# A setup written in another order, three quantisation passes on another engine, and a new table of start times

## The chip, the core and the metric

The kernel runs on one core of one Trainium2 chip. The metric is device time in microseconds (us), the median over runs. A core has engines that work beside one another and wait for each other by semaphores: TensorE (PE) for matrix products and transposes, with its weight loads apart (PEld); VectorE (DVE); ScalarE (ACT); GpSimd (POOL); SyncE (SP), which here only issues transfers (DMAs). Each engine takes its own instructions strictly in their order.

## The reference

Eight sequences of 512 rows of 256 numbers go through a network of two layers. Cut to its steps, with the shapes that matter:

```python
def reference(x, cond_64, ...):                     # x (8, 512, 256)
    y = moe(x, cond_64, ...)                        # router of 8 experts, top 2, and a shared pair
    w = quantise_int4(L0_ffn_kernel)                # scale = max|w| / 7, round, clip
    x = x + (y @ w + bias + (y @ a) @ b)            # layer 0
    c = attention(x, ...)                           # 16 heads of 64, one key head, 512 keys + null key
    #   sim = 8 * l2norm(q) @ l2norm(k) + rel_pos_bias; causal; softmax; @ v; @ Wout; layer norm
    #   rel_pos_bias: h = silu(ln(pos @ w0 + b0)); h = silu(ln(h @ w1 + b1)); h = h @ w2 + b2
    gate = fp4(c) @ fp4(w_gate).T                   # FP4: blocks of 16, scale = max / 6
    up = fp4(c) @ fp4(w_up).T                       # 704 wide
    return x + fp4(silu(gate) * up) @ fp4(w_down).T
```

The matrix after the experts is linear, so the kernel multiplies it into the experts' down weights once: `down_w[e] = down_w[e] @ (w + a @ b)`, for 10 experts (the 8 and the shared pair).

## The kernel before

The program has a setup, a barrier, and a main part. The setup (lines 888 to 1177) loads and prepares what all sequences share. The network for the positions gives 16 rows of 512 numbers, `rows` (L1145), kept in the storage of `xnT`. One DMA (L935) writes each of them 128 times to `bias_rows` in DRAM; from there 16 DMAs (L1302) read them back shifted as `toeplitz`, which every score of the attention needs. The setup also makes the int4 matrix with its low rank part, `ffn0_w` (L1138, in `kv`'s storage), and splits the experts' gate and up weights in a high and a low part (L961, L1121). The position network has two layers: the norm on VectorE (L1092 to L1114), SiLU and a copy on ScalarE (L955, L957), transposes and product on TensorE (L1021, L1029, L1033).

The main part runs sections, one after another on every engine without barriers: the first section does the experts and the first heads of sequence 0; then a section that turns while the ring of one sequence overlaps the next (the middle one six times); then the last ones. A step is a pair such as ("E", 3). Names used here: XT, XTr: x transposed and split (L1520, L1379, L1809); XB: the bias row added to x (L1325, on GpSimd); RT, RTr, RW: router (L1530, L1766 to L1803); E, Er: gate and up product of an expert and what VectorE and ScalarE make of it (L1544, L1392, L1821); D, Dr: its down product and the sum into x (L1557, L1838, L1844); LN, NT, KV, Q, Qs, QT: norm, its transposes, keys and values, queries (L1861, L1585, L1595, L1610, L1339, L1619); S: scores (L1641). Only in the first section there are WD, WM (`down_w` transposed and multiplied by `ffn0_w`, L1567 and L1576, five groups of two experts) with their copies WDr and WMr (L1374, L1481); WF, 27 passes on VectorE that quantise the three FP4 weights (nine steps of `fp4_step` for each, L746 to L761); and WT, WTr, which transpose the quantised weights (L1723, L1730, L1489 to L1494).

In what order each engine takes the steps is decided when the program is built: `schedule` puts the open step first that can start soonest by the rough durations in `parts` and by its start time in the table `WANTED`, a number for every step. Four banks of PSUM (`ring`) are handed out in TensorE's order; a unit of TensorE waits until its bank's last user has read it (`FREED_BY`).

## Time and profile before

| | |
|---|---|
| median of 3 runs | 1718.25 us (1715.99 to 1718.34) |
| the profiled execution's own time | 1718.08 us |
| its span in the trace | 1716.1 us |
| busy: PE, DVE, ACT, POOL | 1598.7, 1301.8, 867.4, 178.7 us |
| last instruction of the setup on VectorE | starts at 61.36 us |
| first transposes of the main part | 64.02 us |

### The profile page before, as it was taken

The page shows a single profiled execution, that of the slowest core. Times are in us where ns is not written, and L with a number is a line of the kernel's source. Part 1 is how long each engine was busy: PE and PEld are TensorE (multiplying, and loading weights), DVE is VectorE, ACT ScalarE, POOL GpSimd, SP SyncE. Part 2 cuts the span into 40 slices and gives each one's busy share as a digit, 9 for nine tenths or more (in the row PEclk, how much of TensorE's full clock was granted, in tenths as well). Part 3 has the DMA queues.
Part 4 walks back from the last instruction along what each step waited for, and adds up shares of the span by engine and source line. Part 5 has one row for each costly group of instructions (what it writes and reads, how often), then busy time and mean ns, then how long its engine had stood idle before and what let it go on. Part 6 is the DMA issues. An engine that isn't in the chain of part 4 may idle for free.

```text
span 1716.1 us, 29312 instructions
## 1 busy us (share of the span) xinstructions
PE 1598.7 (93%) x9328; PEld 1143.7 (67%) x9328; DVE 1301.8 (76%) x3768; ACT 867.4 (51%) x2428; POOL 178.7 (10%) x149
## 2 busy tenths in 40 slices
PE   3797999999999999999999999999999999999975
PEld 2574777677766776677766776677766776665653
DVE  4795677878777877877777877778777878777753
ACT  1314455546465545646456545645457454566640
POOL 2002010110002000110002000110011100010000
PEclk8797999999999999999999999999999999999987
DMA  7870000000000000000000000000000000000000
GB/s 193 124 146 13 1 4 5 2 15 4 4 4 16 1 4 6 3 17 4 4 4 16 1 5 4 5 17 4 4 4 16 1 4 5 4 4 4 4 4 6
DMA packets 24410, 29.53 MB, mean 17 GB/s; under 512 B 2814, under 2 KB 19238, under 8 KB 24262
## 3 DMA queue, kind: packets, MB, share of 16 engines
q1 hardware_dynamic: 23056, 25.96, 6.9%
q0 software_dynamic: 576, 1.71, 0.4%
q8 instruction: 78, 1.28, 0.3%
q14 instruction: 70, 0.57, 0.1%
q10 hardware_dynamic: 630, 0.01, 0.0%
HBM read 18.23 MB, written 9.44 MB: 16 GB/s over the span
## 4 chain that ended last, share of the span: by engine, by line
PE 83%; DVE 5%; issue 4%; ACT 3%; POOL 0%; DVEq 0%; POOLq 0%; ACTq 0%
PE ring L1544 13%; PE ring L1697 9%; PE scores L1641 9%; PE attn_out L1663 9%; PE probs_t L1651 8%; PE ring L1557 8%; PE ring L1610 6%; PE ring L1680 6%; PE ring L1713 5%; PE attn_out L1668 3%; PE ring L1619 2%; PE ring L1705 1%; ACT sb_late L1439 1%; PE ring L1595 1%; DVE sb_late L1936 1%
## 5 line engine op out<-in xcount | busy, mean ns | idle before, releaser
L1936 DVE CUSTOM_DVE_ANT_0 sb_late<-scores,sb_toeplitz,sb_null_s 128x512 f32<-128x512 f32 (+3 forms) x512 | 269.8, 547 | 98.6 <-PE scores L1641 53.7
L1439 ACT ACTIVATE sb_late<-probs_t 128x256 f32<-128x256 f32 (+3 forms) x479 | 209.4, 437 | 254.4 <-PE probs_t L1651 235.4
L1435 ACT ACTIVATE sb_late<-sb_late,sb_minus_max 128x512 f32<-128x512 f32 (+3 forms) x512 | 284.2, 557 | 89.0 <-DVE sb_minus_max L1936 85.1
L1651 PE MATMUL probs_t<-sb_ident,sb_late 128*128 128x128 f32 x1280 | 235.6, 283 | 28.5 <-ACT sb_late L1439 27.2
L1651 PEld LDWEIGHTS probs_t<-sb_ident,sb_late 128*128 128x128 f32 x1280 | 155.0, 142 | 108.4 <-issue 76.3
L1663 PE MATMUL attn_out<-sb_late,sb_values 128*64 128x256 f32 x1280 | 169.9, 395 | 3.9 <-ACT sb_late L1439 3.9
L1557 PE MATMUL ring<-sb_down_w,sb_hidT 128*128 128x256 f32 x640 | 155.4, 382 | 0.0
L1339 POOL TENSOR_TENSOR sb_qss<-sb_qss,sb_minus_half 128x16 f32<-128x16 f32 x32 | 93.3, 2914 | 494.6 <-DVE sb_qss L1904 494.6
L1557 PEld LDWEIGHTS ring<-sb_down_w,sb_hidT 128*128 128x128 f32 x640 | 115.5, 190 | 17.3 <-issue 2.1
L1610 PE MATMUL ring<-sb_wq_w,sb_xnT 128*128 128x512 f32 x256 | 123.8, 609 | 1.5 <-DVE sb_q_low L1922 1.5
L1663 PEld LDWEIGHTS attn_out<-sb_late,sb_values 128*64 128x64 f32 x1280 | 83.1, 138 | 58.8 <-issue 28.1
L1680 PE MATMUL ring<-sb_wout_w,sb_late 128*128 128x256 f32 x512 | 116.3, 380 | 0.0
L1641 PE MATMUL scores<-sb_k_high,sb_q_high 64*128 64x512 f32 (+3 forms) x512 | 112.1, 435 | 0.0
L1821 DVE TENSOR_TENSOR sb_hidT<-ring,sb_hidT 128x512 f32<-128x512 f32 x160 | 107.8, 681 | 3.9 <-PE ring L1544 2.7
L1680 PEld LDWEIGHTS ring<-sb_wout_w,sb_late 128*128 128x128 f32 x512 | 96.0, 190 | 12.6
L1844 DVE SCALAR_TENSOR_TENSOR sb_x_tok<-ring,sb_weights,sb_x_tok 128x256 f32<-128x256 f32 x224 | 95.4, 476 | 4.8 <-PE ring L1557 4.6
L1435 ACT ACTIVATION_READ_ACCUMULATOR sb_late<-sb_late,sb_minus_max 128x1 f32 x512 | 96.8, 189 | 0.0
L1713 PE MATMUL ring<-sb_fd_w,sb_late 128*128 128x256 f32 x384 | 92.6, 393 | 1.9 <-ACT sb_late L1475 1.8
L1392 ACT ACTIVATE sb_hidT<-ring 128x512 f32<-128x512 f32 x80 | 47.4, 592 | 91.1 <-PE ring L1544 90.1
L1697 PE MATMUL ring<-sb_fg_w,sb_late 128*128 128x352 f32 x256 | 90.9, 478 | 0.9 <-ACT sb_late L1463 0.8
L1641 PE MATMUL scores<-sb_mask_row,sb_mask_one 64*128 64x512 bf16 (+3 forms) x512 | 80.2, 310 | 7.5 <-DVE sb_minus_max L1936 7.4
L1697 PE MATMUL ring<-sb_fu_w,sb_late 128*128 128x352 f32 x256 | 86.8, 462 | 0.0
(240 smaller groups left out, 2957.4 us busy)
## 6 DMA issues: line engine op xcount, KB each, us to landing
bias_rows<-sb_xnT SPq DMA_DIRECT2D x1, 5120.0 KB, 54.0
sb_x_tok<-in_x_dram SPq DMA_DIRECT2D x8, 512.0 KB, 4.7
sb_toeplitz<-bias_rows SPq DMA_DIRECT2D x16, 256.0 KB, 5.1
out_dram<-sb_late SPq DMA_DIRECT2D x32, 128.0 KB, 1.7
sb_stage<-in_L_cond_w_gate_dram SPq DMA_DIRECT2D x2, 512.0 KB, 6.1
sb_wq_w<-in_L_cond_Wq_dram SPq DMA_DIRECT2D x1, 1024.0 KB
sb_wout_w<-in_L_cond_Wout_dram SPq DMA_DIRECT2D x8, 128.0 KB
sb_down_w<-in_L_cond_w_down_dram POOLq DMA_DIRECT2D x1, 1024.0 KB, 11.7
```

The lines of the kernel that those rows point to most:

```text
L1435: act.activation(prob[:, n % 3, 0:width], prob[:, n % 3, 0:width], ACT.Exp, scale=-1.0, bias=minus_max[:, n:n + 1], accum_out=row_sum[:, n ...
L1439: copy_probs(act, q, n, lambda out, in_: act.activation(out, in_, ACT.Copy))
L1544: mm = pe.matmul(w[:, :], a[:, c, e, :].bitcast(F32R), b[:, c, :].bitcast(F32R), start=(n == 0), stop=(n == len(steps) - 1))
L1557: mm = pe.matmul(w[:, k * D:(k + 1) * D], hidT[:, place(e) % HIDS, t * P:(t + 1) * P], down_w[:, e, :], start=True, stop=True)
L1610: mm = pe.matmul(w[:, :], xnT[:, c, t * P:(t + 1) * P], wq_w[:, c, half * 512:(half + 1) * 512], start=(c == 0), stop=(c == DC - 1))
L1641: mm = pe.matmul(scores[r][:, 0:width], a[rows, :], b[rows, 0:width], start=(n == 0), stop=(n == len(products) - 1), tile_position=(r * DH ...
L1651: mm = pe.transpose(probs_t[:, j * P:(j + 1) * P], prob[:, n % 3, j * P:(j + 1) * P], ident[:, :])
L1663: mm = pe.matmul(attn_out[r * DH:(r + 1) * DH, 0:2 * P], values[:, j, :], probT[:, (2 * i + r) % PAIRS, j, :, :].rearrange("p h t -> p (h ...
L1680: pe.matmul(w[:, 0:D], oT[:, j, :], wout_w[:, j, :], start=(j == 0), stop=False)
L1697: mm = pe.matmul(w[:, 0:HH], xqT[:, c, :], fw[:, c, at:at + HH], start=(c == 0), stop=(c == DC - 1))
L1713: mm = pe.matmul(w[:, 0:D], hT[:, k, :], fd_w[:, k, :], start=(k == 0), stop=(k == HK - 1))
L1936: dve.tensor_tensor_reduce(prob[:, n % 3, 0:width], scores[n % 2][:, 0:width], toeplitz[:, h, SEQ - width:SEQ], -1.0, null_s[:, t % 2, 1, ...
```

## The change

**The table.** All numbers of `WANTED` are new, and so the order in every section. Of `after`, which says what each step waits for: the first queries no longer follow the second product of keys and values, the queries' scaling (Qr) follows the keys' norm (KN), and the transposes of quantised weights (WT) needn't follow the last expert.

**WD and WM** leave the first section. The setup does the same 20 transposes and 20 products, between the two layers of the position network.

**Three of nine passes** of each FP4 weight (add, subtract, multiply; steps 6 to 8) go from VectorE to GpSimd, nine in all.

**The setup** orders its loads and steps anew. The first layer of the position network waits for three rows only. The null key's row, the int4 scale's maximum over partitions and the low rank product stand earlier. `down_w` is loaded by SP rather than GpSimd; `wout_w` comes last of the weights. The second layer's SiLU follows the five groups of `down_w`. The last product of the network is made for 128 partitions (eight copies of the 16 rows) at once, and eight DMAs, each from 16 partitions, store them; these now stand in the main part, behind the barrier.

The diff, cut (the table's two first numbers stand for all):

```diff
-        "WF": f"V{2 * F4H_TIMES[i % F4H]}", "WT": "T.45", "WTr": "A.53", "WD": "T.44", "WDr": "A.53", "WM": "T1.75", "WMr": "A.5",
+        "WF": f"G{F4G_TIMES[i % F4H]}" if i % F4H in F4G else f"V{2 * F4H_TIMES[i % F4H]}", "WT": "T.45", "WTr": "A.53",
...
 F4H, F4X = 9, 10
+F4G = (6, 7, 8)
+F4G_TIMES = (0, 0, 0, 0, 0, 0, 3.5, 3.5, 2.9)
...
-        "WT": [("WF", (min(i // 4, 2) + 1) * F4H - 1), ("D", 2 * EXPERTS[-1] + 1)] + ([("WT", i - 1)] if i else []),
...
+        "WT": [("WF", (min(i // 4, 2) + 1) * F4H - 1)] + ([("WT", i - 1)] if i else []),
...
-        "Q": [("NTr", 0), ("NTr", 1), ("KV", 1)] + ([("QT", i // 2 * 2 - 1)] if i > 3 else []),
-        "Qc": [("Q", i)], "Qe": [("Qc", 2 * i), ("Qc", 2 * i + 1)], "Qs": [("Qe", i)], "Qr": [("Qs", i), ("NL", (4 * i - 5) % (4 * TT))],
+        "Q": [("NTr", 0), ("NTr", 1)] + ([("QT", i // 2 * 2 - 1)] if i > 3 else []),
+        "Qc": [("Q", i)], "Qe": [("Qc", 2 * i), ("Qc", 2 * i + 1)], "Qs": [("Qe", i)], "Qr": [("Qs", i), ("KN", 0), ("NL", (4 * i - 5) % (4 * TT))],
...
-        "D": (6660, -19698, ...
+        "D": (-346398, 3819, ...
...
-        rows = xnT[0:H, :, :].rearrange("p c t -> p (c t)")[:, 0:SEQ + P]
+        rows = xnT[:, :, :].rearrange("p c t -> p (c t)")[:, 0:SEQ + P]
...
-                    for r, v in enumerate((w0[0, :], b0, g0, b1, g1)):
...
-                    sp.dma_start(n_w2[:, :, :], w2.rearrange("(c p) n -> p c n", p=P)).then_inc(ld_pos, 16)
-                    sp.dma_start(n_b2[:, :], b2.rearrange("(n o) -> n o", o=1)).then_inc(ld_pos, 16)
...
+                    for r, v in enumerate((w0[0, :], b0, g0)):
+                        pos_row(r, v, ld_pos)
...
+                    sp.dma_start(n_w1[:, :, :], w1.rearrange("(c p) n -> p c n", p=P)).then_inc(ld_w1, 16)
+                    sp.dma_start(down_w[:, 0:NE, :], w_down.rearrange("e m n -> m e n")).then_inc(ld_moe, 16)
+                    sp.dma_start(down_w[:, NE:NX, :], sw_down.rearrange("(e m) n -> m e n", m=M)).then_inc(ld_moe, 16)
+                    for r, v in ((3, b1), (4, g1)):
+                        pos_row(r, v, ld_w1)
...
-                        if n >= 2:
-                            sp.wait_ge(stage_low, n - 1)
...
+                    for n in range(2):
+                        expert_inputs(n)
+                    sp.dma_start(n_w2[:, :, :], w2.rearrange("(c p) n -> p c n", p=P)).then_inc(ld_w2, 16)
+                    sp.dma_start(wq_w[:, :, :], wq.rearrange("(c p) n -> p c n", p=P)).then_inc(ld_wq, 16)
+                    for n in range(2, 2 * DC):
+                        sp.wait_ge(stage_low, n - 1)
+                        expert_inputs(n)
+                    for r in range(2):
+                        for g in range(H // PG):
+                            rows_of = wout[(PG * g + 2 * r) * DH:(PG * g + 2 * r + 2) * DH, :]
+                            sp.dma_start(wout_w[r * DH:(r + 1) * DH, 2 * g:2 * g + 2, :],
+                                         rows_of.rearrange("(c d) n -> d c n", c=2)).then_inc(ld_wout, 16)
...
-                    sp.wait_ge(rows_ready, 1)
-                    sp.dma_start(bias_rows[:, :, :], rows[:, :].unsqueeze(1).broadcast_to([H, P, SEQ + P]))\
-                      .then_inc(rows_stored, 16)
-
...
+                    for r in range(COPIES):
+                        act.dma_start(n_b2[r * H:(r + 1) * H, :], b2.rearrange("(n o) -> n o", o=1)).then_inc(ld_b2, 16)
+
...
+                    def down_combined(g):
+                        act.wait_ge(down_made, g + 1)
+                        for k, e in enumerate(EXPERTS[g * WGRP:(g + 1) * WGRP]):
+                            a = act.activation(down_w[:, e, :], scores[g % 2][:, k * D:(k + 1) * D], ACT.Copy)
+                        a.then_inc(down_kept, 1)
+
+                    pos_hidden(0)
+                    down_transposed(0)
+                    high_part(0)
+                    high_part(1)
+                    down_transposed(1)
+                    down_combined(0)
+                    down_transposed(2)
+                    high_part(2)
+                    down_combined(1)
+                    down_transposed(3)
+                    high_part(3)
+                    down_combined(2)
+                    down_transposed(4)
+                    down_combined(3)
+                    down_combined(4)
+                    pos_hidden(1)
...
+                    pool.wait_ge(nss_ready, 1)
+                    pool.tensor_tensor(null_ss[:, 1:2], null_ss[:, 0:1], minus_half[0:1, 0:1], ALU.pow)\
+                        .then_inc(nrn_ready, 1)
                     pos_pow(0)
-                    pool.dma_start(down_w[:, 0:NE, :], w_down.rearrange("e m n -> m e n")).then_inc(ld_moe, 16)
-                    pool.dma_start(down_w[:, NE:NX, :], sw_down.rearrange("(e m) n -> m e n", m=M)).then_inc(ld_moe, 16)
+                    pool.wait_ge(kmax_part, 1)
+                    pool.partition_all_reduce(kmax[:, 1:2], kmax[:, 0:1], P, bass.bass_isa.ReduceOp.max)\
...
+                    pe.wait_ge(ld_moe, 32)
+                    down_transposes(0)
...
+                    pe.wait_ge(ffn0_ready, 1)
+                    down_transposes(1)
+                    down_products(0)
+                    for g in range(2, NX // WGRP):
+                        down_transposes(g)
+                        down_products(g - 1)
+                    down_products(NX // WGRP - 1)
+
+                    pe.wait_ge(down_copied, NX // WGRP)
+                    pos_transposes(1)
+                    pe.wait_ge(pos_copied, 2)
+                    pe.wait_ge(down_kept, NX // WGRP)
+                    pe.wait_ge(w2_spread, 1)
+                    for c in range(DC):
+                        mm = pe.matmul(scores[0][:, :], w2_wide[:, c, :], phT[:, c, :], start=(c == 0), stop=(c == DC - 1))
+                    mm.then_inc(pos_h, 1)
 
                     pe.wait_ge(nullv_ready, 1)
-                    pe.wait_ge(ld_null, 16 * 19)
+                    pe.wait_ge(ld_wout, 16 * 2 * (H // PG))
...
+                    dve.wait_ge(nrn_ready, 1)
+                    dve.scalar_tensor_tensor(out=null_rows[:, 1, :], in0=null_rows[:, 0, :], scalar=null_ss[:, 1:2],
...
                     dve.wait_ge(ld_kern, 48)
                     dve.tensor_reduce(kmax[:, 0:1], n_kern[:, :, :], AX.XY, ALU.max, apply_absolute_value=True)\
                        .then_inc(kmax_part, 1)
+                    pos_normalised(0)
...
-                    low_parts(range(0, DC))
-                    pos_layer(1)
-                    low_parts(range(DC, 2 * DC))
-                    dve.wait_ge(pos_h, 2)
-                    dve.wait_ge(cleared, CLEARED)
-                    dve.tensor_scalar(rows[:, 0:SEQ], scores[0][0:H, :], n_b2[:, 0:1], None, ALU.add)\
...
+                    low_part(0)
+                    low_part(1)
+
+                    dve.wait_ge(pos_h, 1)
+                    dve.wait_ge(pos_act, 1)
...
+                    pos_normalised(1)
+
+                    low_part(2)
+                    low_part(3)
                     dve.wait_ge(pe_null, 1)
+                    dve.wait_ge(ld_wq, 16)
...
+                    dve.wait_ge(pos_h, 2)
+                    dve.wait_ge(cleared, CLEARED)
+                    dve.wait_ge(ld_b2, 16 * COPIES)
+                    dve.tensor_scalar(rows[:, 0:SEQ], scores[0][:, :], n_b2[:, 0:1], None, ALU.add)\
...
+                    sp.wait_ge(rows_stored, 16 * COPIES)
...
+            sp.wait_ge(rows_ready, 1)
+            for r in range(COPIES):
+                sp.dma_start(bias_rows[:, r * H:(r + 1) * H, :],
+                             rows[r * H:(r + 1) * H, :].unsqueeze(1).broadcast_to([H, H, SEQ + P])).then_inc(rows_stored, 16)
...
-            run_sections(pool, "G", {"XB": add_bias, "LN": ln_pow, "KN": k_pow, "Qs": q_pow,
+            run_sections(pool, "G", {"WF": weights_quantised, "XB": add_bias, "LN": ln_pow, "KN": k_pow, "Qs": q_pow,
...
+                    act.wait_ge(rows_stored, 16 * COPIES)
```

### Where instructions stand

TensorE in the setup. Before, from the first layer's transposes to the first rows of the main part (`ph_act` is the position network's hidden layer, `n_w` its weights, `kv` holds `ffn0_w`, `x` is the transposed `down_w`):

```order
L1021 MATMUL ring<-sb_ident,sb_ph_act 128x128 x8
L1029 MATMUL ring<-sb_n_w,sb_phT 128x256 x8
L1041 MATMUL attn_out<-sb_ident,sb_n_a 16x128 x2
L1045 MATMUL scores<-sb_n_b,sb_aT 128x256 x2
L1021 MATMUL ring<-sb_ident,sb_ph_act 128x128 x8
L1033 MATMUL scores<-sb_phT,sb_n_w 16x512 x2
L1051 MATMUL probs_t<-sb_null_rows,sb_ones_row 128x64
L1057 MATMUL attn_out<-sb_wout_w,sb_null_v 16x256 x8
L889 UNCONDITIONAL_BRANCH
L1508 UNCONDITIONAL_BRANCH
L1567 MATMUL ring<-sb_ident,sb_down_w 128x128 x8
L1576 MATMUL ring<-sb_kv,sb_x 128x256 x4
```

Between the two sets of transposes (L1021) stands only the first layer's product and the low rank part; `down_w` comes behind the branches that end the setup.

TensorE there after the change, from the same transposes on (line numbers are those of the changed kernel; `down_t` is the transposed `down_w`, `w_wide` the last weights spread to 128 columns):

```order
L1079 MATMUL attn_out<-sb_ident,sb_down_w 128x128 x4
L1114 MATMUL ring<-sb_n_w,sb_phT 128x256 x8
L1079 MATMUL ring<-sb_ident,sb_down_w 128x128 x4
L1089 MATMUL scores<-sb_kv,sb_down_t 128x256 x4
L1079 MATMUL ring<-sb_ident,sb_down_w 128x128 x4
L1089 MATMUL scores<-sb_kv,sb_down_t 128x256 x4
L1079 MATMUL attn_out<-sb_ident,sb_down_w 128x128 x4
L1089 MATMUL scores<-sb_kv,sb_down_t 128x256 x4
L1079 MATMUL ring<-sb_ident,sb_down_w 128x128 x4
L1089 MATMUL scores<-sb_kv,sb_down_t 128x256 x8
L1069 MATMUL ring<-sb_ident,sb_ph_act 128x128 x8
L1132 MATMUL scores<-sb_phT,sb_w_wide 128x512 x2
```

The transposes and products of `down_w` stand behind the first layer's product and ahead of the second layer's transposes; the main part then begins with x.

VectorE at the start of the main part, before (`late` holds the weights being quantised, `x_low` is the low part of x):

```order
L752 SCALAR_TENSOR_TENSOR sb_late<-sb_late 128x1536
L754 TENSOR_SCALAR sb_late<-sb_late 128x1536
L1809 TENSOR_TENSOR sb_x_low<-ring,sb_x_high 128x512
L756 TENSOR_SCALAR sb_late<-sb_late 128x1536
L1809 TENSOR_TENSOR sb_x_low<-ring,sb_x_high 128x512
L758 TENSOR_TENSOR sb_late<-sb_late 128x1536
L760 TENSOR_TENSOR sb_late<-sb_late 128x1536
L761 TENSOR_TENSOR sb_late<-sb_late 128x1536
L1766 TENSOR_TENSOR sb_logits<-ring,sb_router_g 128x32
L1768 TENSOR_TENSOR sb_logits<-ring,sb_logits 128x32
```

Nine passes of the first weight end here before the router's logits (L1766).

VectorE there after the change:

```order
L754 SCALAR_TENSOR_TENSOR sb_late<-sb_late 128x1536
L1890 TENSOR_TENSOR sb_x_low<-ring,sb_x_high 128x512 x2
L756 TENSOR_SCALAR sb_late<-sb_late 128x1536
L758 TENSOR_SCALAR sb_late<-sb_late 128x1536
L1847 TENSOR_TENSOR sb_logits<-ring,sb_router_g 128x32
L1849 TENSOR_TENSOR sb_logits<-ring,sb_logits 128x32
L1854 MAX sb_top<-sb_logits 128x8 x4
L1858 MAX_INDEX sb_top_at<-sb_top,sb_logits 128x8 x4
L1859 TENSOR_TENSOR sb_pick<-sb_logits,sb_top 128x4x8
L1861 TENSOR_TENSOR sb_pick<-sb_top 128x4x2
L1902 TENSOR_TENSOR sb_hidT<-ring,sb_hidT 128x512
```

The three passes at L758, L760 and L761 are gone from it, and the router's small operations follow sooner.

GpSimd in the main part after the change, from its first instruction there (`x_tok` is x, `rstd` and `knorm` belong to the norms of rows and keys, `qss` to the queries'):

```order
L1435 TENSOR_TENSOR sb_x_tok<-sb_x_tok,sb_ffn_bias 128x1024
L760 TENSOR_TENSOR sb_late<-sb_late 128x1536
L762 TENSOR_TENSOR sb_late<-sb_late 128x1536
L763 TENSOR_TENSOR sb_late<-sb_late 128x1536
L760 TENSOR_TENSOR sb_late<-sb_late 128x1536
L762 TENSOR_TENSOR sb_late<-sb_late 128x1536
L763 TENSOR_TENSOR sb_late<-sb_late 128x1536
L760 TENSOR_TENSOR sb_late<-sb_late 128x1408
L1441 TENSOR_TENSOR sb_rstd<-sb_var,sb_minus_half 128x4
L762 TENSOR_TENSOR sb_late<-sb_late 128x1408
L763 TENSOR_TENSOR sb_late<-sb_late 128x1408
L1445 TENSOR_TENSOR sb_knorm<-sb_knorm,sb_minus_half 128x4
```

Before, the rows of `late` weren't there. They now stand behind the bias sum (L1435); of the third weight's three passes two stand behind the power of the rows' norm (L1441) and ahead of that of the keys' (L1445).

## Rows read from the trace of the kernel before

**Rows 1.** the page, part 4: the chain that ended last, by engine

```profile
PE 83%; DVE 5%; issue 4%; ACT 3%; POOL 0%; DVEq 0%; POOLq 0%; ACTq 0%
```

**Rows 2.** busy time by stretch, steady turns (length, each engine, PEclk, DMA)

```profile
547.40:744.05 196.65, 192.58 (x1146) 138.57 (x1145) 153.86 (x456) 106.25 (x301) 21.07 (x16) 0.98 0.02 7
...
940.48:1134.35 193.87, 189.55 (x1146) 136.44 (x1145) 153.31 (x456) 106.11 (x301) 21.07 (x17) 1.00 0.02 7
```

**Rows 3.** the same view, setup and the first section

```profile
0.00:63.00 63.00, 26.14 (x80) 15.81 (x80) 31.53 (x80) 10.07 (x9) 9.23 (x21) 0.78 0.75 180
63.00:125.50 62.50, 60.69 (x285) 51.02 (x286) 60.56 (x108) 14.43 (x29) 3.71 (x1) 0.97 0.84 137
125.50:158.00 32.50, 21.93 (x94) 14.45 (x92) 17.33 (x35) 12.10 (x24) 5.83 (x4) 0.76 0.06 16
```

**Rows 4.** timeline of the setup (start, length, engine, line)

```profile
2.73 0.46 SPq L897 DMA_DIRECT2D sb_pos_rowsb<-in_L_cond_g_dram  x1
...
11.85 1.67 DVE L1092 SCALAR_TENSOR_TENSOR sb_ph<-sb_pos_rowsb,sb_pos 128x256 f32<-128x256 f32 x4 [3.92 <-DMA sb_n_b<-in_L_cond_b_dram]
...
23.95 6.46 PE L1029 MATMUL ring<-sb_n_w,sb_phT 128*128 128x256 f32 x16 [1.11 <-ACT sb_phT L957]
27.83 0.38 POOL L994 PARTITION_ALL_REDUCE sb_kmax<-sb_kmax  x1 [5.82 <-issue]
...
32.87 0.69 DVE L1138 TENSOR_TENSOR sb_kv<-scores,sb_n_kern 128x512 f32<-128x512 f32 x1
...
42.35 1.22 DVE L1114 TENSOR_TENSOR sb_ph<-sb_ph,sb_pos_rowsb 128x1024 f32<-128x1024 f32 x1
...
47.80 3.60 PE L1033 MATMUL scores<-sb_phT,sb_n_w 128*16 128x512 f32 x4 [1.11 <-ACT sb_phT L957]
...
52.51 0.64 SPq L935 DMA_DIRECT2D bias_rows<-sb_xnT  x1
...
55.10 6.15 PE L1057 MATMUL attn_out<-sb_wout_w,sb_null_v 128*16 128x256 f32 x16
...
61.36 0.41 DVE L1177 COPY sb_null_w<-attn_out 16x256 f32<-16x256 f32 x1 [1.16 <-PE attn_out L1057]
```

**Rows 5.** timeline of the first section

```profile
64.02 1.97 PE L1567 MATMUL ring<-sb_ident,sb_down_w 128*128 128x128 f32 x8 [2.77 <-DVE sb_fd_w L2049]
...
66.83 1.76 DVE L752 SCALAR_TENSOR_TENSOR sb_late<-sb_late 128x1536 f32<-128x1536 f32 x1
...
68.76 1.04 PE L1520 MATMUL ring<-sb_ident,sb_x_tok 128*128 128x128 f32 x8
...
71.80 3.62 PE L1576 MATMUL ring<-sb_kv,sb_x 128*128 128x256 f32 x16
...
72.59 3.71 POOL L1325 TENSOR_TENSOR sb_x_tok<-sb_x_tok,sb_ffn_bias 128x1024 f32<-128x1024 f32 x1 [18.55 <-DVE sb_x_low L1809]
...
74.12 3.79 DVE L760 TENSOR_TENSOR sb_late<-sb_late 128x1536 f32<-128x1536 f32 x1
...
77.37 0.70 PE L1544 MATMUL ring<-sb_x_high,sb_gate_high 128*128 128x512 f32 x2
```

**Rows 6.** one line of the program, L1916: durations min/median/max

```profile
L1916 DVE TENSOR_TENSOR sb_null_s<-sb_null_s,sb_null_b x32: 160/167/2346, 149.7 to 1602.7; 128x16 f32<-128x16 f32 x32
```

**Rows 7.** chain of waits, 90 to 106 us (start, length, what)

```profile
95.57 5.51 PE ring L1544 x24
...
103.35 2.59 PE ring L1557 x12
```

**Rows 8.** timeline of GpSimd behind the experts, power of the keys' norm

```profile
139.69 1.01 POOL L1335 TENSOR_TENSOR sb_knorm<-sb_knorm,sb_minus_half 128x4 f32<-128x4 f32 x1 [9.81 <-DVE sb_knorm L1885]
```

**Rows 9.** DMA issues (KB each, us to landing)

```profile
bias_rows<-sb_xnT SPq DMA_DIRECT2D x1, 5120.0 KB, 54.0
...
sb_toeplitz<-bias_rows SPq DMA_DIRECT2D x16, 256.0 KB, 5.1
...
sb_pos_rowsb<-in_L_cond_g_dram SPq DMA_DIRECT2D x2, 128.0 KB, 4.5
```

477 lines of the change are left out of this document (231 added, 246 removed), and 372 rows, old and new, of the table WANTED.

## The prediction

> **What bounds the kernel now.** I first read the chain that ended last: TensorE holds 83% of it [rows 1]. Then the busy time by stretch. In a steady turn of the middle section TensorE is busy 192.58 of 196.65 us or 189.55 of 193.87 [rows 2]: it idles 4.1 to 4.3 us, and VectorE, at 153 to 154, has room. The two turns differ by 2.8 us although the work is the same; in the longer one the granted clock is 0.98 instead of 1.00. So in the steady part, most of the 1716.1 us, a new order can give back at most some 4 us a turn, and can lose any amount. The start is different [rows 3]. In the setup TensorE is busy 26.14 of 63 us, VectorE 31.53: nothing is full, a chain of dependent steps sets its end. From 63 to 125.5 us both are full, TensorE 60.69 and VectorE 60.56 of 62.5. From 125.5 to 158 us a chain through the norm, keys, queries and GpSimd's power runs with TensorE busy 21.93 of 32.5. Of these three stretches the change rewrites the first two and leaves the third's steps as they are.
>
> The sum is made against the profiled execution, 1718.08 us (its span 1716.1 and 2.0 around it); the median of the runs is 1718.25, 0.2 above it, so what I get is shifted by 0.2.
>
> **A, the setup.** Before, its chain was: position rows in at 11.85 us, first layer's product 23.95 to 30.4, `ffn0_w` at 32.87, the second layer's norm done at 42.35 + 1.22 = 43.6, last product 47.80 to 51.4, null product 55.10 to 61.25, last copy to 61.77 [rows 4].
> The first layer waited for eight loads, the last a column of `b2`. Now it waits for three; the third issue ends at 3.2 us and such a row lands 4.5 us on [rows 4, 9]: 7.7 us, 4.1 earlier. Everything to the hidden rows moves by this, so the first product starts near 20 and, behind the low rank product (moved ahead of it) and four transposes, at 21. It took 6.46 us, so it ends at 27.5 instead of 30.4. `ffn0_w` waited for the maximum over partitions, before which GpSimd spent 5.82 us without a cause shown, and then for TensorE, which stood in the first product [rows 4]. Both are moved ahead: some 21 us instead of 33.6, early enough for the products of `down_w`.
> Added on TensorE behind 27.5: 16 of the 20 transposes and 20 products (40 records). At 2.4 GHz a transpose takes 1.04/8 = 0.13 us and a record 3.62/16 = 0.226; at 1.2 GHz 1.97/8 = 0.246 and 6.46/16 = 0.404 [rows 4, 5]. That is 2.1 + 9.0 = 11.1 us fast, 3.9 + 16.2 = 20.1 slow: end at 38.6 to 47.6. ScalarE's copies (two of 0.4 and one of 0.6 a group, estimated from the 1.1 us that it needs for this in rows of its size) run beside the next group. The second layer's norm on VectorE lies beside it too (it ended 13.2 us behind the first product, with GpSimd's wait for a cause in between: 40.7 at the latest). Cover that goes: ScalarE's second SiLU is now queued behind the last group's copies, and TensorE's second transposes behind it. So what follows the groups is serial: copies 0.8, SiLU 1.1, eight transposes 1.0 to 2.0, copy 1.0, last product 1.8 to 3.6, null product 3.1 to 6.15, last copy 0.4, and some 1.2 of semaphores: 10.4 to 16.2. End of the setup at 49 (all fast) to 64 (all slow) instead of 61.8. TensorE ran slow nearly throughout the setup and fast only from 68 us, about 4 us into the new work that began at 64 [rows 5]; now it is kept busy from 17 us on, so I take fast from the second group on, slow again behind the wait for the SiLU: 56. **A = -5.8, range -12 to +2.**
> The other loads: `down_w` (1.25 MB) now lies ahead of the experts' inputs in SP's queue, `wout` and the FP4 weights behind them; at the 180 GB/s of the setup [rows 3] all 10 MB are in by 56 us, with 1 to 2 us to spare at worst. Eight more small issues on ScalarE end before its first SiLU. GpSimd's six loads stand behind the maximum and land before 35 us. The store of the rows starts at 57 instead of 52.51 and, from the same 16 partitions at a time, I take the same 54.0 us [rows 9]: 111, and the 16 reads, 5.1 us each and overlapped, 14 us more: 125. Queued behind the eight stores on SP are these reads and the next sequence's x, which nothing asks for in this stretch. ScalarE writes `xnT` behind the norm, not before 118. So it costs nothing; it would from 7 us later on.
>
> **B, the first section up to the norm.** Before, it took from 61.8 to 125.5, 63.7 us. Removed from TensorE: 20 transposes and 40 records, 2.6 + 9.0 = 11.6 us at the fast rate. Removed from VectorE: nine passes, six of 1.75 and three of 1.6 (estimated by length) = 15.3 us [rows 5]. But the first expert product, at 77.37, cannot come forward by all of this. From the setup's end: 2.2 us to the barrier and the memsets (64.02), VectorE's passes up to 66.83 + 1.76 = 68.6, the two x_low after them 1.4: 8.3 us; the router's 16 records 1.9 to 3.2. So experts start 10.2 to 11.5 us in, not 15.6: 4 to 5 gained. From there TensorE needs 20 times 1.38 and 20 times 0.865, 44.9 us [rows 7], and one unit of WT, 0.6; before, this took 48.1 with 1.8 of WM in it. So 1 more, and 4 of the 5 WT units move from behind the last expert into the third stretch, where TensorE was idle: nothing. Without any stall B would be -6.
> Now GpSimd. Its 128x1024 addition shows 3.71 us, but a VectorE pass ran in its first 1.5; and VectorE's pass beside it takes 3.79 instead of 1.76, starting at 74.12, the addition ending at 76.30 [rows 5]. A 128x16 operation of VectorE takes 0.167 at the median and 2.346 when it meets that addition [rows 6]. The two take turns: the addition itself is 76.30 - 74.09 = 2.2 us, and a 128x1536 pass 3.3, one of 1408 3.0; nine are 6 x 3.3 + 3 x 3.0 = 28.8 us in which VectorE's operations of that kind wait.
> The Trainium skill, "SBUF — State Buffer", section "Who interferes with whom", says that only a VectorE instruction with two SBUF inputs, or in a two-port mode, contends with a GpSimd one that reads SBUF. The trace agrees for the two pairs above; by that rule the sums into x and the hidden products, which have one input in PSUM, pass freely.
> What meets a pass: behind the first weight's second pass VectorE waits for the bias sum (2.2), and the router's short chain, two SBUF inputs in most of its links, meets all three of the first weight's: 1.9 + 1.0 + 3.1. That is 8 us on VectorE, against 5.3 saved there; TensorE runs ahead by four banks (four units of 1.38) and so feels 3 to 5 of it. For the second and third weight the order leaves 11.9 and 6 us of free operations beside the passes. I take a stall of 4.5. **B = -1.5, range -6 to +8.** The third weight's passes share GpSimd's queue with the norms' powers: two of 3.0 follow the first power and end 1.0 + 6.0 = 7 us after its start; the keys' power came 1.0 + 9.8 us after it [rows 8]: nothing.
>
> **C, the rest.** Of the third stretch only the order of queries and keys' wait changes, 0. In six turns of the middle section and the sections around, the steps are the same and TensorE's work too; 0, range -1 to +1 us in each of about seven turns [rows 2]: **C = 0, -7 to +7.**
>
> Sum: 1718.08 - 5.8 - 1.5 + 0.2 = 1711.0 us.
>
> **Rivals.**
> 1. Everything fits: setup fast throughout (49) and no stall (-6), C at 0 or a little better: -12 - 5 = -17, 1701. For it: the setup's TensorE work becomes dense. Against: rows 5 and 6 show the wait, and the router's chain can't avoid it.
> 2. The setup keeps its length: slow clock to the end, or a late load; the store and the chain move with it. B -1.5, A 0 to +2: 1717.5. For it: the first product ran 6.46 us slow though TensorE was busy before it.
> 3. Slower: GpSimd's passes shut VectorE out wherever they fall, from the start of the section to the norm. If VectorE stands still for all 28.8 us, it gets 28.8 - 15.3 = 13.5 us more than before in a stretch that it fills to 60.56 of 62.5: B = +11.5, with A: +5.7, 1724. It decides from a stall of 12 us on, where it eats A and the 6 of B. By the rule of the Trainium skill above this can't be, since most of VectorE's work there has an input in PSUM; without the rule nothing excludes it.
> 4. The new order is worse in every steady turn: +1.5 us in seven, +10.5 - 7.3 = +3, 1721. Against: TensorE's idle time of 4 us shows that the old one wasn't tight either, so the sign is open.
>
> **Chances.** Forecast 0.52, rival 1 0.18, rival 2 0.13, rival 3 0.09, rival 4 0.08. Nothing under 0.2%, 3.4 us, can be told from no change here. Of the forecast 0.46 lies beyond that on the fast side, with rival 1 0.64, and of rival 4's mirror image some more from the others: faster 0.68, within 0.2% 0.17, slower 0.15. The likeliest alone spans 1704 to 1718; with rivals 1, 2 and part of 3 and 4 the range is 1697 to 1722.
>
> **What would show it.** Right: VectorE's last setup copy at 53 to 59 us; the eight products of the first group at 0.404 a record, the last at 0.226; first expert product 10 to 12 us behind the setup; GpSimd's passes near 3.3 us, and VectorE operations of 0.17 us showing 1 to 3 us in the router; the norm's power at 118 to 122 us instead of 139.69 - 9.81 - 1.0 = 128.9; the stores landed by 112 and no wait for them; turns at 194 to 197 us. Wrong: a wait of ScalarE's `xnT` write for the stores; passes near 5 us, which would hold TensorE at its hidden products; turns outside 192 to 198 us, in which case the table decides and not the setup.

## The result and the profile after

The changed kernel takes 1688.52 us (median of 4 runs, 1685.29 to 1691.45) against 1717.51 us; the ratio is 0.9832, with a 95% interval of 0.9808 to 0.9856: 29 us, 1.7%, faster. Taken once more beside later experiments it measured 1686.48 us. The forecast was 1711.0 with a range of 1697 to 1722, so the direction was right and the size off by a factor of four. The profiled execution is the fastest of the four, 1685.29 us with a span of 1683.3, so the two profiles are 32.8 us apart, 4 more than the medians.

I split this by marks that both programs have: the last copy of the setup, the power of the rows' norm on GpSimd in each sequence, and the end.

| stretch | before | after | gain | forecast |
|---|---|---|---|---|
| start to the last copy of the setup | 61.8 | 48.2 | 13.6 | 5.8 (A) |
| to the norm's power of sequence 0 | 67.1 | 67.2 | -0.1 | 1.5 (B) |
| to that of sequence 1 | 175.0 | 173.5 | 1.5 | 0 (C) |
| six turns, to that of sequence 7 | 1175.0 | 1159.5 | 15.5 | 0 (C) |
| to the end | 237.3 | 235.0 | 2.3 | 0 (C) |

The time by stretch of the changed kernel (start:end, length, busy time of TensorE, its weight loads, VectorE, ScalarE and GpSimd with counts, granted clock, DMA share, GB/s):

```profile
0.00:48.20 48.20, 34.29 (x140) 24.60 (x140) 31.83 (x81) 15.81 (x24) 7.42 (x19) 0.96 0.79 216
48.20:115.37 67.17, 54.52 (x228) 45.22 (x228) 60.79 (x114) 9.11 (x15) 25.70 (x9) 0.87 0.61 141
...
482.65:676.75 194.10, 191.36 (x1145) 136.89 (x1145) 154.55 (x459) 104.93 (x297) 21.09 (x16) 0.99 0.02 7
870.80:1063.23 192.43, 189.69 (x1146) 135.75 (x1145) 154.27 (x459) 105.24 (x297) 21.09 (x16) 1.00 0.02 7
```

The setup's end varies from profile to profile: in nine profiles of programs with this same setup its last copy ends between 46.6 and 50.4 us, so the 13.6 of the table is good to about 2 us.

In the setup TensorE is now busy 34 of 48 us, where it was 26 of 63 [rows 3]. A steady turn takes 192.4 or 194.1 us instead of 193.9 or 196.6 [rows 2]. TensorE's busy time in the shorter kind is the same as before, 189.7 against 189.6; what fell is its idle time, from 4.3 to 2.7 us. In the longer kind TensorE is busy 1.7 us more, at a clock that rounds to 0.99. The share of TensorE in the chain that ended last rose from 83% [rows 1] to 85%.

The setup, in the timeline (start, length, engine, line, idle time before in brackets):

```profile
20.61 5.25 PE L1114 MATMUL ring<-sb_n_w,sb_phT 128*128 128x256 f32 x16
25.71 0.60 PE L1079 MATMUL ring<-sb_ident,sb_down_w 128*128 128x128 f32 x4
...
32.64 3.94 PE L1089 MATMUL scores<-sb_kv,sb_down_t 128*128 128x256 f32 x16
38.36 1.06 PE L1069 MATMUL ring<-sb_ident,sb_ph_act 128*128 128x128 f32 x8 [1.78 <-ACT sb_ph_act L976]
40.54 3.37 PE L1132 MATMUL scores<-sb_phT,sb_w_wide 128*128 128x512 f32 x4 [1.11 <-ACT sb_phT L978]
43.84 3.88 PE L1138 MATMUL attn_out<-sb_wout_w,sb_null_v 128*16 128x256 f32 x16
...
47.76 0.41 DVE L1269 COPY sb_null_w<-attn_out 16x256 f32<-16x256 f32 x1 [3.00 <-PE attn_out L1138]
```

The first product starts at 20.61 (forecast: 21) and takes 5.25 us instead of 6.46 [rows 4]. The rest of the five groups runs from 25.71 to 36.58 us, at 1.89/8 = 0.236 us a record, the fast rate throughout. Behind them the null product follows its predecessor without a gap and takes 3.88 us, not 6.15 [rows 4].

The first section, on VectorE, GpSimd and TensorE:

```profile
57.09 2.99 DVE L758 TENSOR_SCALAR sb_late<-sb_late 128x1536 f32<-128x1536 f32 x1
...
60.55 0.37 DVE L1854 MAX8 sb_top<-sb_logits 128x8 f32<-128x8 f32 x4
...
61.63 2.04 DVE L1859 TENSOR_TENSOR sb_pick<-sb_logits,sb_top 128x32 f32<-128x32 f32 x1
...
65.08 2.15 DVE L1869 TENSOR_TENSOR sb_rsum<-sb_exps 128x4 f32<-128x4 f32 x1
...
67.67 2.46 DVE L1873 TENSOR_TENSOR sb_top_w<-sb_exps,sb_rsum 128x8 f32<-128x8 f32 x1
...
56.35 2.90 POOL L1435 TENSOR_TENSOR sb_x_tok<-sb_x_tok,sb_ffn_bias 128x1024 f32<-128x1024 f32 x1 [25.81 <-DVE sb_x_low L1890]
60.16 3.47 POOL L760 TENSOR_TENSOR sb_late<-sb_late 128x1536 f32<-128x1536 f32 x1 [0.90 <-DVE sb_late L758]
...
116.36 3.15 POOL L762 TENSOR_TENSOR sb_late<-sb_late 128x1408 f32<-128x1408 f32 x1
...
71.76 4.49 PE L1656 MATMUL ring<-sb_down_w,sb_hidT 128*128 128x256 f32 x12 [2.52 <-DVE sb_hidT L1902]
...
116.43 6.54 DVE L1953 TENSOR_SCALAR sb_qn<-sb_x,sb_mv,sb_rstd 128x256 f32<-128x256 f32 x4 [1.14 <-POOL sb_rstd L1441]
...
123.12 1.94 PE L1664 MATMUL ring<-sb_ident,sb_qn 128*128 128x128 f32 x8 [11.00 <-DVE sb_qn L1953]
```

VectorE's second pass (L758) meets the bias sum of GpSimd and takes 2.99 us instead of 0.95; three operations of the router that elsewhere take some 0.2 us take 2.04, 2.15 and 2.46. Then TensorE waits 2.52 us for a hidden product. The last two rows were not foreseen: the norm's application, four operations on 128x256, takes 6.54 us beside the third weight's passes, and TensorE waits 11.00 us in front of it. Its shortest and longest operation in the changed kernel, then the same place in the kernel before:

```profile
L1953 DVE TENSOR_SCALAR sb_qn<-sb_x,sb_mv,sb_rstd x4: 401/1573/3232, 116.4 to 122.6; 128x256 f32<-128x256 f32 x4
```

```profile
129.92 1.38 DVE L1872 TENSOR_SCALAR sb_qn<-sb_x,sb_mv,sb_rstd 128x256 f32<-128x256 f32 x4 [1.14 <-POOL sb_rstd L1331]
131.44 1.49 PE L1585 MATMUL ring<-sb_ident,sb_qn 128*128 128x128 f32 x8 [3.58 <-DVE sb_qn L1872]
```

The first of the four takes 3.23 us beside the first pass (3.15), the second 2.74 beside the second (2.59), the last two 0.40 each behind them. Not every VectorE operation beside a pass waits: the four of MAX8 took 0.37 us in all there, as quick as elsewhere, and so did the operations with an input in PSUM.

The stores and the reads behind them (durations of issues, first and last start; then landing times min, median, max):

```profile
L1408 SPq DMA_DIRECT2D sb_toeplitz<-bias_rows x16: 343/434/670, 83.7 to 91.6; - x16
L1419 SPq DMA_DIRECT2D bias_rows<-sb_xnT x8: 346/3110/4128, 48.8 to 68.1; - x8
...
DMA to landing us min/median/max: 2.7/5.7/16.0
```

The eight stores go out from 48.8 us and the first read follows at 83.7: 35 us, where one store took 54.0 [rows 9].

### The profile page after: what moved, and what is told of

It is laid out like the page before. It is cut to its first block, busy times and chain, and to the rows that moved or that the text cites. A ratio compares the mean times of both kernels' runs of the same rounds, so it can differ in the third digit from the quotient of the medians.

```text
span 1683.3 us, 29341 instructions
## 1 busy us (share of the span) xinstructions
PE 1585.3 (94%) x9328; PEld 1132.3 (67%) x9328; DVE 1298.9 (77%) x3773; ACT 862.8 (51%) x2415; POOL 204.1 (12%) x156
## 4 chain that ended last, share of the span: by engine, by line
PE 85%; DVE 5%; issue 4%; ACT 3%; POOL 0%; DVEq 0%; POOLq 0%; ACTq 0%
PE ring L1645 13%; PE scores L1723 10%; PE ring L1779 9%; PE probs_t L1733 9%; PE attn_out L1745 9%; PE ring L1656 8%; PE ring L1762 6%; PE ring L1692 6%; PE ring L1795 5%; PE attn_out L1750 3%; PE ring L1701 2%; PE ring L1787 1%; PE ring L1674 1%; ACT sb_late L1546 1%; PE ring L1631 1%
## 5 line engine op out<-in xcount | busy, mean ns | idle before, releaser
L1546 ACT ACTIVATE sb_late<-probs_t 128x512 f32<-128x512 f32 (+3 forms) x466 | 203.9, 438 | 232.7 <-PE probs_t L1733 227.2
L1745 PEld LDWEIGHTS attn_out<-sb_late,sb_values 128*64 128x64 f32 x1280 | 81.1, 136 | 56.8 <-issue 25.9
L1795 PEld LDWEIGHTS ring<-sb_fd_w,sb_late 128*128 128x128 f32 x384 | 74.0, 197 | 15.5 <-issue 5.4
```

The lines of the kernel that those rows point to most:

```text
L1546: copy_probs(act, q, n, lambda out, in_: act.activation(out, in_, ACT.Copy))
L1745: mm = pe.matmul(attn_out[r * DH:(r + 1) * DH, 0:2 * P], values[:, j, :], probT[:, (2 * i + r) % PAIRS, j, :, :].rearrange("p h t -> p (h ...
L1795: mm = pe.matmul(w[:, 0:D], hT[:, k, :], fd_w[:, k, :], start=(k == 0), stop=(k == HK - 1))
```

## The experiments

All are compared with runs of the kernel before on the same chip; its medians lay between 1715.0 and 1718.2 us. The ratio to it and its 95% interval stand in brackets; 0.001 is 1.7 us. Two changed kernels from different chips are compared by their ratios. A fall is a stretch in which the granted clock is 0.5 (1.2 GHz) instead of 1.00.

**The table.** Sections 1 to 4 of `WANTED` hold the same steps in both kernels, so their numbers can be exchanged; section 0 can't.

```diff
 # after_oldtables: the changed kernel
-WANTED = (new0, new1, new2, new3, new4)
+WANTED = (new0, old1, old2, old3, old4)
 # before_newtables: the kernel before
-WANTED = (old0, old1, old2, old3, old4)
+WANTED = (old0, new1, new2, new3, new4)
```

> The changed kernel with the old table's numbers for all sections but the first (setup, first section and GpSimd passes as changed). Milestones of the two profiles put 13.6 of the 32.8 us in the setup, 0 in the first section, 1.5 before the first steady turn, 15.5 in six steady turns and 2.3 behind them. Theory 'table': the order in the steady turns makes that 15.5 and most of the rest: this kernel takes 1703 to 1708 us, its turns 193.8 to 196.9 us as before. Rival 'state of the clock': the dips of the granted clock in the turns come from something else (setup, chance), not from the order: turns stay at 192.4 to 194.1 and the time at 1688 us.

> The kernel before with the new table's numbers for all sections but the first. Theory 'table': 1718 - 17 to -19 = 1699 to 1701 us, turns of 192.4 to 194.1 us; the dip of the granted clock some 127 us into a turn, which follows two idle stretches of TensorE of 1.2 us, is gone in every turn. Rival: 1717 us and turns of 193.8 to 196.9.

Measured: after_oldtables 1703.03 us (ratio 0.9926, 0.9909 to 0.9942), before_newtables 1697.66 us (0.9903, 0.9886 to 0.9919), with the kernel before at 1715.0. So the table alone is worth 17.3 us to the kernel before, and the rest alone 12.0; together 29. The two parts add up. The six turns of after_oldtables take 1175.0 us, as in the kernel before. Its granted clock falls at the same places too, six times in six turns; with the new numbers it falls twice, in the changed kernel as in before_newtables. The table was the larger half of the gain, and I had given it nothing.

**The middle section alone.**

```diff
 # before_new_middle: the kernel before
-WANTED = (old0, old1, old2, old3, old4)
+WANTED = (old0, old1, new2, old3, old4)
```

> The kernel before with the new table's numbers for the middle section alone (its six turns); the sections ahead of and behind it keep the old ones. With all four later tables it took 1697.7 us against 1715.0. The milestones of that profile put 14.9 of its 20.4 us of span in the six turns. Theory 'the turns': 1702 to 1705 us, turns of 192.4 to 194.1. Rival 'the seams': the sections before and behind carry more than a third, 1707 to 1711 us.

Measured: 1700.57 us (0.9921, 0.9902 to 0.9940) against 1715.37. By the ratios 13.5 of the table's 16.6 us are in the six turns (by the medians 14.8 of 17.3).

**What is different in a turn.** Some 125 us into a turn (counted from the bias sum) TensorE idles twice in the old order, and the clock falls behind it. The kernel before, first TensorE's rows, then busy time by stretch:

```profile
672.23 0.34 PE L1641 MATMUL scores<-sb_mask_row,sb_mask_one 64*128 64x384 bf16 x2 [1.21 <-DVE sb_minus_max L1936]
...
674.73 0.87 PE L1651 MATMUL probs_t<-sb_ident,sb_late 128*128 128x128 f32 x3 [1.16 <-ACT sb_late L1439]
...
546.00:551.00 5.00, 5.00 (x36) 4.52 (x36) 5.00 (x6) 0.36 (x2) 3.87 (x2) 1.00 0.00 0
551.00:556.00 5.00, 5.00 (x21) 3.96 (x20) 3.73 (x27) 1.06 (x3) 0.56 (x1) 0.66 0.00 0
667.00:671.00 4.00, 3.76 (x31) 2.36 (x29) 3.82 (x10) 2.40 (x7) 0.00 (x0) 1.00 0.02 4
671.00:675.00 4.00, 1.63 (x14) 1.15 (x14) 3.90 (x16) 3.10 (x10) 0.00 (x0) 0.96 0.00 0
675.00:679.00 4.00, 4.00 (x24) 2.51 (x24) 3.27 (x7) 2.88 (x10) 0.00 (x0) 0.62 0.00 0
```

TensorE is busy 1.63 of the 4 us from 671; the clock is 0.96, then 0.62. This follows a stretch of idleness; the other fall in the same turn (551 us) does not: TensorE was busy the whole 5 us before it, in the last 2 mostly with the router's 128x16 products. In the six turns the kernel before shows the first kind four times and the second twice; after_oldtables the same. The changed kernel shows the first kind never and the second twice. The other profiles bear this out. Five have the old order in the middle section (before, after_oldtables and before_wf_pool, before_fill, before_null_early below): the first kind four times in six turns in each, the second once or twice. Ten have the new order there unchanged: the first kind never in 60 turns, the second one to four times in six. Which turns are hit isn't fixed by the order: before_wf_pool, with the old one, is hit in others than the kernel before. The 20 us around the place, before and after:

```profile
660.00:680.00 20.00, 17.39 (x109) 11.54 (x110) 17.52 (x49) 12.61 (x37) 2.82 (x1) 0.91 0.00 1
```

```profile
648.00:668.00 20.00, 19.08 (x136) 13.51 (x134) 16.93 (x47) 14.12 (x40) 0.00 (x0) 1.00 0.02 5
```

The new order has the two halves of an expert's product (L1645) between the heads from 647.5 to 651.2 us, where the old one has only scores and what follows them, so TensorE has work while VectorE and ScalarE finish a head; its longest waits there are 0.67 and 0.25 us. To test this I moved two of VectorE's steps in the old order by hand:

```diff
 # before_two_moved: middle section of the kernel before, order of VectorE
+for step, later_than in ((HF 12, M 43), (HF 14, DE 10)):
+    move step behind later_than
```

> The kernel before with its own tables; in the middle section (six turns) two of VectorE's 284 steps are moved by hand: the fourth step of a row tile's FP4 quantisation (L752, 0.88 us) behind the two score steps (L1936) that it stood ahead of, and the sixth (L756) behind the denominators that it stood ahead of. These are the places where TensorE idles twice, 1.2 us each, 125 us into a turn, and where the granted clock then falls to 0.5 for 3.5 us in three of the six turns. Theory 'the gaps': both waits shrink, the dip there vanishes in every turn, and the kernel gains 6 x (1 to 1.8) + 3 x 1.6 = 11 to 15 us of the 17 that the whole new table gave this kernel: 1701 to 1706. Rival 'spread out': the table's gain comes from many small moves, and this gives under 4 us: 1713 to 1717, with the dip still there.

Measured: 1721.99 us (1.0030, 1.0018 to 1.0041), 3.8 us slower by the medians, 5 by the ratio. (The expectation counts three falls of the first kind in the kernel before; its trace has four.) I had the remedy wrong: the first wait shrinks only to 0.97, and the second grows to 1.92. The falls of this kind became more, too:

```profile
673.66 0.52 PE L1655 MATMUL probs_t<-sb_ident,sb_late 128*128 128x128 f32 x3 [1.92 <-ACT sb_late L1443]
...
669.00:673.00 4.00, 1.78 (x14) 1.04 (x14) 3.38 (x11) 2.16 (x7) 0.00 (x0) 1.00 0.00 0
673.00:677.00 4.00, 3.25 (x18) 2.10 (x20) 3.79 (x10) 3.21 (x10) 0.00 (x0) 0.64 0.00 0
```

With 1.92 us of wait here the clock falls at this place in all six turns (at 476, 674, 869, 1067, 1261 and 1459 us). So 0 of 6 turns with waits of 0.67 + 0.25 us, 4 of 6 with 1.21 + 1.16, and 6 of 6 with 0.97 + 1.92, this last in one profile. That looks like dose and effect, but the other kind went from two falls to none in the same profile: six falls in six turns before and after, with 31 us at the slow clock in all instead of 27. The opposite test puts idle time into the new order:

```diff
 # after_gap: after_late_dve (below), middle section, order of VectorE
+for step in (HF 13, HF 14):
+    move step ahead of M 42
```

> The version with seven passes on GpSimd (1678.0 us), in whose middle section two of VectorE's steps (the fifth and sixth of a row tile's FP4 quantisation, 0.53 us each) are moved ahead of the two score steps that they stood behind, at the place that answers to the one 125 us into a turn of the old order. Theory 'idle TensorE brings the dip': the transposes of probabilities there wait about 1 us more, TensorE idles, and the granted clock then falls to 0.5 for some 3.5 us in half or more of the turns: +2 to +2.7 us a turn, 1690 to 1694 us. Rival 'only the wait counts': +0.5 to +1 a turn, no more dips than two in six turns, 1681 to 1684. Rival 'covered': TensorE has expert products at this place in the new order, nothing waits, 1677 to 1680.

Measured: 1687.87 us (0.9841, 0.9828 to 0.9854); its parent has 0.9785 (1678.04 us on another chip), so 10 us more. The waits and the clock in it:

```profile
652.10 0.52 PE L1737 MATMUL probs_t<-sb_ident,sb_late 128*128 128x128 f32 x3 [1.14 <-ACT sb_late L1550]
...
653.86 0.52 PE L1737 MATMUL probs_t<-sb_ident,sb_late 128*128 128x128 f32 x3 [0.40 <-ACT sb_late L1550]
...
530.00:534.00 4.00, 4.00 (x16) 3.14 (x15) 3.35 (x23) 1.99 (x8) 0.16 (x1) 0.61 0.00 0
534.00:538.00 4.00, 4.00 (x23) 3.06 (x22) 2.21 (x14) 0.49 (x4) 0.00 (x0) 0.96 0.00 0
...
660.00:666.00 6.00, 6.00 (x45) 3.94 (x43) 3.21 (x10) 4.12 (x12) 0.40 (x1) 1.00 0.07 25
```

The waits at the place grow from 0.67 + 0.25 to 1.14 + 0.40 us, 0.6 a turn. The clock does not fall there. It falls at the router's narrow products, as in the parent, but in every turn instead of in two of six. So the time fits the first theory (six waits of 0.65 and four more falls of 1.6 us each make 10.3), and its mechanism fails: the fall isn't tied to the wait next to it. Why it finds the router in each turn when a turn takes 194.7 us, and in two of six when it takes 192.4, I can't say from these runs. One regularity is on record: the six falls of after_gap are 194.5 or 194.6 us apart, and where the router's kind hits two neighbouring turns of the changed kernel the distance is 194.6 as well (535.9 and 730.5 us), though that turn takes 194.1. What sets it stays open.

What the traces do give is the price of a fall, a turn with one against a turn without: 194.1 against 192.4, 1.7 us for 3.4 us at the slow clock. The old order's four slow turns each have 6.8 us at the slow clock, in two falls of 3.4 or one of 6.8, and took 11.4 us more than four of 193.8; the changed kernel's two slow turns took 3.3 more than two of 192.4. Of the 15.5 us in six turns, 11.4 - 3.3 = 8.1 thus goes with fewer and shorter falls, and the other 7.4 with turns that are shorter without any fall: TensorE idles 4.3 us in such a turn before and 2.7 after. This is a sum over two profiles and not a test. That the new order takes away the falls of the first kind is shown (20 in 30 turns against none in 60); that it does so by taking away the waits is not, since adding waits to the new order didn't bring them back.

**GpSimd's passes.**

```diff
 # after_wf_dve: the changed kernel
-F4G = (6, 7, 8)
+F4G = ()
 # before_wf_pool: the kernel before, steps 6 to 8 of WF given to GpSimd
-        "WF": f"V{2 * F4H_TIMES[i % F4H]}",
+        "WF": f"G{F4G_TIMES[i % F4H]}" if i % F4H in F4G else f"V{2 * F4H_TIMES[i % F4H]}",
```

> The changed kernel with all nine passes of each FP4 weight on VectorE again. Its first section has VectorE busy 60.8 of 66.0 us; 15.3 us of passes come back, and some 8 to 12 us go that VectorE loses beside GpSimd's passes. Theory 'a real relief': the norm's power comes 4 to 9 us later than at 115.4, 1692 to 1697 us. Theory 'neutral' (what GpSimd takes over it takes from VectorE again by the waits): 1687 to 1690 us. Rival 'they shut VectorE out': 1682 to 1685 us.

> The kernel before with only the three passes of each weight moved to GpSimd (its own tables). TensorE is busy 60.7 of 62.5 us there with down_w's products, so relief of VectorE can bring little: theory 'neutral' 1715 to 1719 us; 'a real relief' 1710 to 1714; 'shut out' 1720 to 1730, where the router's small operations show 2 to 3 us each and the first expert product comes later than 77.4 us.

Measured: after_wf_dve 1692.11 us (0.9866, 0.9850 to 0.9883), before_wf_pool 1716.33 (1.0005, 0.9995 to 1.0015). In the kernel before the passes change nothing that the runs can tell; the likely reason is that TensorE is as full as VectorE there [rows 3]. Once `down_w`'s products are in the setup, they are worth 0.34% by the ratios, 6 us. In after_wf_dve the norm's power comes 76.4 us behind the setup's last copy, not 67.2, so the passes bring 9 us up to there, and lose about half of it at the norm behind it. Without them the power is at 126.9 us, 2.0 ahead of the kernel before: of the 11 us that this profile's setup saves, the section behind it takes 9 back. The stretch from the setup's last copy to the norm's power, in after_wf_dve and in the kernel before:

```profile
50.44:126.90 76.46, 57.38 (x228) 45.95 (x228) 66.67 (x122) 9.18 (x15) 2.94 (x2) 0.86 0.53 124
```

```profile
61.77:128.90 67.13, 63.05 (x300) 52.67 (x300) 63.57 (x119) 16.67 (x34) 3.75 (x2) 0.97 0.80 129
```

TensorE is busy 5.7 us less and VectorE 3.1 us more (25 of the 27 passes stand ahead of the power, not 23), and both idle more. So VectorE is the busier engine there but isn't full (66.7 of 76.5 us), and part of the 9 us can be the new table's order for this section, which came together with the passes on GpSimd. No run has the new setup with an order made for it without them, so the two aren't told apart. The half that is lost at the norm can be had:

```diff
 # after_late_dve: the changed kernel; i is the number of the pass, 0 to 26
-        "WF": f"G{F4G_TIMES[i % F4H]}" if i % F4H in F4G else ...
+        "WF": f"G{F4G_TIMES[i % F4H]}" if i in F4G else ...
-F4G = (6, 7, 8)
+F4G = (6, 7, 8, 15, 16, 17, 24)
 # after_second_pool: the same with
+F4G = (15, 16, 17, 24)
```

> The changed kernel once more, beside the next ones: 1684 to 1691 us as before, turns of 192.4 or 194.1 us (the longer ones with one dip of the granted clock).

> The changed kernel with the last two passes of the third FP4 weight (two of the nine that GpSimd got) on VectorE again, where they come to stand right behind the norm's application; nothing else moves. In the changed kernel that application, four operations on 128x256, takes 6.54 us beside those two passes of GpSimd instead of 1.38, and TensorE waits 11.0 us for it. Theory 'locked out': the application takes 1.4 us again, TensorE waits 5.8, and the kernel gains 5 us (4 to 6). Rival 'hidden': the stretch up to the first scores is set by something else (the keys, GpSimd's powers) and the gain is under 1.5 us; what VectorE then has more of, 3.2 us, lies in its wait for the keys either way.

> The changed kernel with GpSimd keeping only the three passes of the second FP4 weight and the first of the third's; the first weight's three and the third's last two are on VectorE. Against the version with seven on GpSimd (1678.0 us): the first weight's three cost VectorE 5.3 us, and what they cost it beside GpSimd goes: 2.0 at the second pass before them (2.99 instead of 0.95) and 1.9, 2.0 and 2.3 at three operations of the router that took 2.04, 2.15 and 2.46 us: 8.2. Theory 'locked out': 1674 to 1677 us. Rival 'VectorE sets the end': TensorE's banks wait longer for VectorE's hidden products and the time is 1680 to 1685.

Measured: after_again 1686.48 us (0.9830, 0.9815 to 0.9845), after_late_dve 1678.04 (0.9785, 0.9771 to 0.9798), after_second_pool 1683.11 (0.9800, 0.9783 to 0.9817). after_late_dve is the best version found, 8.4 us faster than the changed kernel beside it and 38 us faster than the kernel before. VectorE's and ScalarE's instructions in the trace are the same in the same order as in the changed kernel but for the two passes. In it:

```profile
113.24 1.38 DVE L1953 TENSOR_SCALAR sb_qn<-sb_x,sb_mv,sb_rstd 128x256 f32<-128x256 f32 x4 [1.14 <-POOL sb_rstd L1441]
114.54 1.62 DVE L762 TENSOR_TENSOR sb_late<-sb_late 128x1408 f32<-128x1408 f32 x1
116.19 1.62 DVE L763 TENSOR_TENSOR sb_late<-sb_late 128x1408 f32<-128x1408 f32 x1
...
114.77 1.94 PE L1664 MATMUL ring<-sb_ident,sb_qn 128*128 128x128 f32 x8 [5.83 <-DVE sb_qn L1953]
```

The application takes 1.38 us again and TensorE waits 5.83 instead of 11.00. From this power to the first one of the head output's norm is 71.2 us, where the changed kernel has 77.2 and 78.9 in its two profiles. That is 6 to 8 us, more than the 5.2 of the wait; the clock, which stood at 0.5 from 116.1 to 129.8 us, is back at 123.2 here. after_second_pool refutes the theory that giving the first weight's passes back to VectorE brings some 3 us: 0.9800 against 0.9785 is 2.6 us slower, with intervals that overlap, so the 3 us aren't there. The rival's reason, that VectorE sets the end of the first section, is neither shown nor excluded by it: the norm's power comes at 115.9 us, but with one and the same first section it came at 112.2, 113.8 and 115.5 (after_late_dve, after_gap and, below, after_one_store).

```diff
 # after_xlow: after_late_dve, first section, order of VectorE
+for step in (XTr 0, XTr 1):
+    move step ahead of WF 3
```

> The version with seven passes on GpSimd (1678.0 us) with the two low parts of x on VectorE ahead of the fourth pass of the first FP4 weight instead of behind it, at the start of the main part, where TensorE waits 4.65 us for them. Theory 'TensorE starts sooner': the router's products start 1.5 to 1.8 us sooner, the experts too, and since TensorE and VectorE both are nearly full up to the norm, 0.5 to 1.8 us of it stay: 1676 to 1677.5. Rival 'VectorE sets the end': the same work in another order, 1678 us, plus or minus 1.

Measured: 1680.90 us (0.9807, 0.9793 to 0.9822). The first expert product comes 1.1 us sooner (57.1 against 58.2) and the norm's power doesn't (114.5, within the 112.2 to 115.5 above). The kernel got no faster; if anything it is slower than its parent (0.9785, 0.9771 to 0.9798), which the rival doesn't say.

**The setup.**

```diff
 # before_fill: the kernel before, TensorE, setup
+for _ in range(80): pe.transpose(attn_out[:, 0:P], ident, ident)    # behind the low rank product
 pos_layer(1)
+for _ in range(16): pe.transpose(attn_out[:, 0:P], ident, ident)
 # after_no_down: the changed kernel, setup; leaves the matrix behind the experts out of the result
-    all of down_transposes, down_products, down_transposed, down_combined
 # before_null_early: the kernel before, VectorE and GpSimd, setup
+    null row's chain and null values' copies, around low_parts(range(0, DC))
 pos_layer(1)
-    null row's chain and null values' copies
```

> The kernel before with 96 extra transposes of the unit matrix into an unused part of PSUM on TensorE in the setup: 80 behind the low rank product, where TensorE idles from 32 to 44.7 us, and 16 behind the last product of the position network. Theory 'idle time costs the clock': the granted clock stays at 1.0 to about 51 us instead of falling to 0.5 at 32.5, the null product takes 3.1 to 3.9 us instead of 6.15, the first section begins at the full clock, and the kernel gets 2 to 5 us faster by more work. Rival 'clock by the calendar': it falls anyway, the extra 80 then take 16 to 20 us, and the setup gets 3 to 8 us longer.

> The changed kernel without the transposes, products and copies of down_w in the setup (the experts then use down_w as loaded, so the matrix behind the experts is left out of the result). Theory 'the work fills idle time and keeps the clock': 11 us of TensorE's work removed shortens the setup by 0 to 4 us only (the second layer's norm sets its end then), the clock falls to 0.5 by 36 us and the null product takes 6 us again: last copy at 44 to 48 us instead of 47.8. Rival 'the work is on the path': the setup ends 9 to 11 us earlier, at 37 to 39 us.

> The kernel before with only the null key's small steps moved in the setup: the chain of VectorE and GpSimd on the null row (L1152 to L1158, GpSimd's power) and the null values' copies stand before the second layer of the position network, not behind its last product, where TensorE idled 3.1 us for them. Theory 'part of the setup's gain': the setup ends 2.5 to 3.5 us earlier (58 us instead of 61.4), and the kernel gains 2 to 4 us. Rival 'given back': the first section is held by VectorE and TensorE both, and by the clock, and the gain of the whole kernel is under 1 us.

Measured: before_fill 1717.05 us (1.0005, 0.9996 to 1.0014), after_no_down 1688.04 (0.9834, 0.9819 to 0.9849), before_null_early 1716.69 (0.9995, 0.9983 to 1.0006). TensorE's rows of before_fill, then of after_no_down:

```profile
31.80 8.95 PE L1049 MATMUL attn_out<-sb_ident 128*128 128x128 f32 x80
44.34 1.09 PE L1021 MATMUL ring<-sb_ident,sb_ph_act 128*128 128x128 f32 x8 [3.58 <-ACT sb_ph_act L955]
...
53.63 3.63 PE L1061 MATMUL attn_out<-sb_wout_w,sb_null_v 128*16 128x256 f32 x16
```

```profile
34.74 1.97 PE L1059 MATMUL ring<-sb_ident,sb_ph_act 128*128 128x128 f32 x8 [8.96 <-ACT sb_ph_act L976]
...
41.45 3.63 PE L1117 MATMUL attn_out<-sb_wout_w,sb_null_v 128*16 128x256 f32 x16
...
47.46 0.40 DVE L1248 COPY sb_null_w<-attn_out 16x256 f32<-16x256 f32 x1
```

With filler the 80 transposes run at 0.11 us each, the second layer's in 1.09 instead of 1.97 us, the null product in 3.63 instead of 6.15, and the setup ends at 59.1 instead of 61.8: idle time does cost the clock, and keeping it is worth 2.6 us of setup. before_null_early ends its setup at 59.5, 2.3 us sooner. For the whole kernel the filler brings nothing (its interval leaves no room for 2.6 us). For before_null_early no gain is shown, but its interval reaches 2.9 us: its profile still had 2.0 of 2.3 at the norm's power (126.8 against 128.9) and 1.6 of the 1716.1 us in the end, within the spread of its runs. after_no_down shows that the 11 us of `down_w` in the setup are free: without them the setup ends at 47.9 us instead of 48.2, since VectorE, busy without a gap from 39.0 us to its last copy, sets the end in TensorE's place.

**The store.**

```diff
 # after_one_store: after_late_dve, SyncE behind the barrier
-for r in range(COPIES):
-    sp.dma_start(bias_rows[:, r * H:(r + 1) * H, :], rows[r * H:(r + 1) * H, :]...)
+sp.dma_start(bias_rows[:, :, :], rows[0:H, :]...)
```

> The version with seven passes on GpSimd (1678.0 us) with the rows stored by one DMA from 16 partitions behind the barrier, as the kernel before did it ahead of it, instead of eight DMAs from 128 partitions. In the changed kernel the eight were issued from 48.8 and all had landed by 83.7 us, 35 us; the single one took 54.0 before. Theory 'more partitions read faster, and nobody waits': it takes 50 to 56 us again, the reads come at 100 to 103 us, and the time stays at 1676 to 1680. Rival 'one queue of eight is no faster': it takes 35 us here too, since the other loads that slowed it before are over.

Measured: 1680.81 us (0.9782, 0.9762 to 0.9801); its parent has 0.9785.

```profile
L1408 SPq DMA_DIRECT2D sb_toeplitz<-bias_rows x16: 348/438/628, 102.9 to 110.6; - x16
...
DMA to landing us min/median/max: 2.7/5.0/54.0
```

The single store takes 54.0 us again. The expectation's rival blames the other loads, but there were none beside it in the kernel before either: the last load lands at 50.2 us there and the store goes out at 52.51. In both it moves some 100 GB/s from start to end; the eight together reach 216 to 262 GB/s between 60 and 70 us. So it is its 16 source partitions, or its being one DMA, that make it slow; these two weren't told apart. The reads start 19 us later, and nobody waits.

## Why the prediction was wrong, point by point

**C, the step that failed: forecast 0 with -7 to +7, measured -19.3 (1.5 + 15.5 + 2.3).** With C at nothing, what the first two stretches gained (13.5 us) would have made some 1705 in the sum, within the range; C put the time outside. That TensorE idles only 4.1 to 4.3 us a turn was right, and 4 us a turn was named as the most that a new order can give. From this I took C = 0 with up to 1 us a turn either way. The measured gain was 2.6 us a turn, and before_newtables shows the table alone at 16.6 to 17.3 us. Two things were wrong in the step. I spread C evenly about nothing, with 1 us a turn, although the idle time allowed 4 on the fast side. And the 2.8 us between the two kinds of turn [rows 2], with the clock at 0.98, were noted and then left out of the sum: four of the six old turns were of the long kind, and with the new order falls of the kind at the two waits of 1.2 us never came. What ties a fall to its place stays open, as said above. Rows of TensorE around each fall would have shown the place.

**A, forecast -5.8, measured -13.6: the path was right, the clock on it wrong.** Position rows, first product (start 20.61), `ffn0_w` early and the groups behind it came as worked out. The mis-sized term was the clock: I took slow for the first product, for the first group and again for all behind the wait for SiLU, which gave 56 us for the end; 48.2 was measured. By the terms of the sum, about 1.6 us of the difference are the first product (end at 25.9 where I had 27.5), 1.7 the groups (10.7 us, near the fast 11.1) and 4.6 what follows them (11.6 us, where all slow gave 16.2). There the transposes took 1.06 and the null product 3.88 us, near the fast rate, but the last product 3.37, near the slow 3.6: the clock was at 0.5 from 41.0 to 44.4 us, behind waits of 1.78 and 1.11 us. So "all fast", 49, came close in part by luck. Against the kernel before, of the 13.6 us 4.5 are the first product's earlier end (25.9 against 30.4), 3.7 the wait for the null row and null values, which is gone (51.4 to 55.1), 2.5 the shorter last two products, and the remaining 2.9 the path between. before_null_early and before_fill show the second and third one at a time, 2.3 and 2.6 us.

**The stores, forecast 54 us, measured 35.** "From the same 16 partitions at a time I take the same" was wrong; eight DMAs from 128 partitions, several in flight at once, are faster. It cost nothing either way, as forecast.

**B, forecast -1.5, measured +0.1.** Experts started 11.6 us behind the setup (forecast: 10.2 to 11.5), the meetings cost VectorE 2.0 + 1.9 + 2.0 + 2.3 = 8.2 us (forecast: 8), TensorE felt 2.5 of it in one wait (forecast: 3 to 5), passes took 3.5, 3.5 and 2.8 us (forecast: 3.3). The likely rest is the clock again, at 0.5 from 51 to 65 and from 72 to 75 us, where I had reckoned at the fast rate; in the kernel before it stood at 0.5 for 3.4 us of this stretch. No run separates this. after_wf_dve shows what I had not seen: with `down_w` gone from the section it needs relief of VectorE, or at least another order, before the setup's gain reaches the norm.

**The third weight's passes, forecast nothing, cost 5.2 us on the path.** The text went through GpSimd's own queue, where the keys' power does come in time, and not through what VectorE does beside those passes: the norm's application, which TensorE stands and waits for. after_late_dve measures it.

**The rule of the Trainium skill** ("SBUF — State Buffer", "Who interferes with whom") held in the rows of after: the operations that read PSUM ran beside the passes at their own length (0.68 us for a hidden product), those with two inputs in SBUF waited, and of those with one input in SBUF the TENSOR_SCALAR ones (L758, L1953) waited and MAX8 did not. That section of the Trainium skill has TENSOR_SCALAR among the operations that can run in a two-port mode; that these did is an estimate from their length (128x1536 in 0.95 us, where a pass with two inputs takes 1.75). Applied to L1953 the rule would have given the missed 5 us.

**The rivals and the signs.** Rival 1 ("everything fits", 1701) had the setup right. Rival 3 (shut out everywhere) was false up to the norm: norm's power at 115.4. Rival 4 was the mirror of the truth. Of the signs, the setup's end (53 to 59 us), the norm's power (118 to 122) and most turns (194 to 197) came out earlier than said. The last one failed altogether: turns outside 192 to 198 us were to show that the table decides, and they stayed inside, at 192.4 to 194.1, while the table made the larger half.

## What to carry to other kernels

Where the busiest engine idles 2% in a repeated turn, a new order can still win: here 2.6 of 4.3 us a turn. Look at what its clock does behind each wait, and price turns with and without a fall. When work is handed to GpSimd, list every VectorE operation that stands beside it and takes all its inputs from SBUF, above all single steps on a serial stretch, and look up in the trace which of them wait; moving the two passes that met one such step was worth 8 us. Work that must be done once belongs where its engine idles; here 11 us of products cost nothing in the setup. But the section that they left got no shorter by it: 67.2 us with three passes of each weight on GpSimd, 76.5 without, 67.1 before.

## What the runs showed of the hardware

- A DMA that writes 5120 KB from 16 source partitions took 54.0 us, twice, at some 100 GB/s and with no load beside it; eight of 640 KB from 128 partitions took 35 us in all, at up to 262 GB/s.
- Some VectorE operations with one SBUF source wait for GpSimd too: of four TENSOR_SCALAR of 128x256 the two beside passes took 3.23 and 2.74 us, the others 0.40; one of 128x1536 took 2.99 instead of 0.95. MAX8 and TENSOR_REDUCE from SBUF did not wait (0.15 to 0.19 us beside a pass), nor did operations with an input in PSUM.
- The granted clock fell from 2.4 to 1.2 GHz for 3.4 or 6.8 us, both behind two waits of 1.2 us and behind narrow products (128x16) without a wait; 3.4 us of it cost a turn 1.7 us. Which turns it hits differs between profiles, with one order too, and adding 0.65 us of waiting to a turn at one place made it fall at another in six of six turns, where it had fallen in two.
- At the start of the program TensorE ran at the slow rate (1.97/8 = 0.246 us a transpose). The trace holds no granted clock before 29.5 us in the kernel before and 23.9 us in the changed one, and PEclk counts such time as full, so its 1.00 says nothing there: the first product ran slow in the kernel before (23.95 to 30.4 us, 6.46 us) and partly so in the changed one (20.61 to 25.9 us, 5.25 us).
